# Values and mixing of heads in two halves each, and a new order of work in the step

### What is the reference?

```python
def attn_layer(x, Wqkv, qs, ksc, Wo):
    q, k, v = ...            # x @ Wqkv, 16 heads of 64
    q = l2norm(q) * qs
    k = l2norm(k) * ksc
    q = q * cos * scale + rotate_half(q) * sin * scale
    k = k * cos * inv + rotate_half(k) * sin * inv
    out = local_attention(q, k, v)   # windows of 32, keys of own and previous window, softmax
    return out @ Wo

def ffn_layer(x, g, bln, W1, b1, W2, b2):
    xn = (x - mu) / jnp.sqrt(var + 1e-05) * g + bln
    a, gate = jnp.split(xn @ W1 + b1, 2, -1)
    return a * jax.nn.gelu(gate, approximate=False) @ W2 + b2

for i in range(DEPTH):               # DEPTH = 6
    x = attn_layer(shift_tokens(x), Wqkv[i], q_scale[i], k_scale[i], Wo[i]) + x
    x = ffn_layer(shift_tokens(x), ln_g[i], ln_b[i], W1[i], b1[i], W2[i], b2[i]) + x
```

### Which lines change?

The values products and the mixing of heads are issued as two halves each, both still ended by one signal; in the new order the two halves stand next to each other. The lists of all four engines start at another place in the step. Apart from that turn of the list, the order differs in these places. TensorE: the second half of the value projection stands behind both hidden products and ahead of the transposes of probabilities, where it stood ahead of the hidden products; the second query projection stands ahead of the first transposes of heads. POOL: the table product stands ahead of the additions; the edge copy also; the additions (1,0) stand behind the inverse deviation. DVE: one link of the inverse norm chain is no longer between the first maximum and its differences, the second link stands behind the first reciprocals, and the third behind gated. ACT: the same pieces in the same cyclic order.

```diff
--- before.py
+++ after.py
@@ -779,25 +779,25 @@
                 for s in range(NT + 3):
                     t0, t1, t2, t3 = (tile(s - back) for back in range(4))
                     if t2:
+                        normalise(t2, 0, 0)
                         normalise(t2, 1, 0)
                         normalise(t2, 0, 1)
                         normalise(t2, 1, 1)
-                    if t1:
-                        add_turned(t1, 0, 0)
-                        add_turned(t1, 0, 1)
-                        add_turned(t1, 1, 0)
                     if t0:
                         turn_table(t0)
                     if t3:
+                        edge(t3)
+                    if t1:
+                        add_turned(t1, 0, 0)
+                        add_turned(t1, 0, 1)
+                    if t3:
                         inverse_deviation(t3)
+                    if t1:
+                        add_turned(t1, 1, 0)
                     if t2:
                         probabilities(t2)
                     if t1:
                         add_turned(t1, 1, 1)
-                    if t2:
-                        edge(t2)
-                    if t1:
-                        normalise(t1, 0, 0)
                 pool.wait_ge(end_moments, NOUT)
                 nc.gpsimd.tensor_tensor(end_var[:, :], end_mv[:, :, 1], eps[:, 0:NOUT], ALU.add).then_inc(end_eps, 1)
                 pool.wait_ge(end_eps, 1)
@@ -896,20 +896,13 @@
                     for _ in range(n):
                         turn(bank(GATE_BANK)[:, 0:P], ident)
 
-                def values(t):
-                    wait_shifted(pe, t.index)
-                    wait_halo(pe, t.index)
-                    for part in range(2):
-                        pe.wait_ge(pt_out[part], t.index + 1)
-
-                    after = 2 * min(t.index + 2, NT)
-                    pe.wait_ge(q_turned, after)
-                    pe.wait_ge(q_squared, after)
-                    wait(pe, o_out, per(t, 2, 0))
-                    for h2 in range(PAIRS):
+                def values(t, part):
+                    if part == 0:
+                        values_ready(t)
+                    for h2 in range(4 * part, 4 * part + 4):
                         for parity, val in enumerate((vs[t.buf], vn[t.buf])):
                             for odd in range(2):
-                                h, i = 2 * h2 + odd, 2 * (h2 // 4) + parity
+                                h, i = 2 * h2 + odd, 2 * part + parity
                                 place = h2 * 2 * WIN + parity * WIN
                                 for wi in range(2):
                                     rows = slice(64 * wi, 64 * wi + 64)
@@ -918,16 +911,30 @@
                                         val[rows, h * DH:(h + 1) * DH], pT[rows, odd, i, h2 % 4, :],
                                         start=True, stop=True, skip_group_check=True,
                                         tile_position=(64 * wi, 64 * odd))
-                    last.then_inc(pv_done, 1)
-
-                def mix_heads(t):
-                    weights_ready(t, wo_in, 1)
-                    pe.wait_ge(o_out, per(t, 2, 2))
-                    wait(pe, x_ready, t.index)
-                    for h2 in range(PAIRS):
+                    if part == 1:
+                        last.then_inc(pv_done, 1)
+
+                def values_ready(t):
+                    wait_shifted(pe, t.index)
+                    wait_halo(pe, t.index)
+                    for part in range(2):
+                        pe.wait_ge(pt_out[part], t.index + 1)
+
+                    after = 2 * min(t.index + 2, NT)
+                    pe.wait_ge(q_turned, after)
+                    pe.wait_ge(q_squared, after)
+                    wait(pe, o_out, per(t, 2, 0))
+
+                def mix_heads(t, part):
+                    if part == 0:
+                        weights_ready(t, wo_in, 1)
+                        wait(pe, x_ready, t.index)
+                    pe.wait_ge(o_out, per(t, 2, part + 1))
+                    for h2 in range(4 * part, 4 * part + 4):
                         last = nc.tensor.matmul(bank(LN_BANK)[:, WO_COLS], wo[t.wpar][:, h2, :], oT[:, h2, :],
                                                 start=(h2 == 0), stop=(h2 == PAIRS - 1))
-                    last.then_inc(wo_done, 1)
+                    if part == 1:
+                        last.then_inc(wo_done, 1)
 
                 def turn_middle(t):
 
@@ -958,20 +965,31 @@
                                                 start=True, stop=True)
                     last.then_inc((up_done, gate_done)[part], 1)
 
-                for s in range(NT + 2):
-                    t0, t1, t2 = (tile(s - back) for back in range(3))
+                for s in range(NT + 3):
+                    t0, t1, t2, t3 = (tile(s - back) for back in range(4))
+                    if t3:
+                        hidden(t3, 0)
+                    if t1:
+                        project_values(t1, 1)
+                    if t2:
+                        turn_probabilities(t2, 0)
+                        turn_probabilities(t2, 1)
+                    if t3:
+                        mix_hidden(t3)
+                    if t2:
+                        values(t2, 0)
+                        values(t2, 1)
                     if t0:
                         project_keys(t0, 0)
                         project_keys(t0, 1)
                         project_queries(t0, 0)
+                        project_queries(t0, 1)
                     if t1:
                         turn_heads(t1, 0, 0)
-                    if t0:
-                        project_queries(t0, 1)
-                    if t1:
                         turn_heads(t1, 1, 0)
                     if t2:
-                        mix_heads(t2)
+                        mix_heads(t2, 0)
+                        mix_heads(t2, 1)
                     if t1:
                         turn_heads(t1, 0, 1)
                         turn_heads(t1, 1, 1)
@@ -984,17 +1002,8 @@
                         turn_normalised(t2)
                     if t0:
                         project_values(t0, 0)
-                        project_values(t0, 1)
                     if t2:
                         hidden(t2, 1)
-                        hidden(t2, 0)
-                    if t1:
-                        turn_probabilities(t1, 0)
-                        turn_probabilities(t1, 1)
-                    if t2:
-                        mix_hidden(t2)
-                    if t1:
-                        values(t1)
 
                 for e in range(NOUT):
                     f = tile(NT - NOUT + e)
@@ -1084,22 +1093,8 @@
                                          bank(S_BANK + half).rearrange("p (i g q) -> p i g q", g=4, q=WIN),
                                          ACT.Copy).then_inc(pt_out[half], 1)
 
-                for s in range(NT + 3):
-                    t0, t1, t2, t3 = (tile(s - back) for back in range(4))
-                    if t3:
-                        normalised(t3)
-                    if t2:
-                        exponentials(t2, 0)
-                    if t3:
-                        normalised_out(t3)
-                    if t2:
-                        exponentials(t2, 1)
-                    if t3:
-                        gates(t3)
-                    if t2:
-                        probabilities_out(t2, 0)
-                        probabilities_out(t2, 1)
-                        halo_of_next(t2)
+                for s in range(NT + 2):
+                    t0, t1, t2 = (tile(s - back) for back in range(3))
                     if t1:
                         values_out(t1, 0)
                         values_out(t1, 1)
@@ -1121,6 +1116,20 @@
                         queries_out(t1, 1)
                     if t0:
                         squares(t0, 1, 1)
+                    if t2:
+                        normalised(t2)
+                    if t1:
+                        exponentials(t1, 0)
+                    if t2:
+                        normalised_out(t2)
+                    if t1:
+                        exponentials(t1, 1)
+                    if t2:
+                        gates(t2)
+                    if t1:
+                        probabilities_out(t1, 0)
+                        probabilities_out(t1, 1)
+                        halo_of_next(t1)
 
             @block.vector
             def _(dve):
@@ -1270,10 +1279,17 @@
                 for s in range(NT + 3):
                     t0, t1, t2, t3 = (tile(s - back) for back in range(4))
                     if t2:
+                        maximum(t2, 0)
+                        differences(t2, 0)
+                        maximum(t2, 1)
+                    if t1:
+                        inverse_norm(t1, 0)
+                    if t2:
+                        differences(t2, 1)
                         sums(t2, 0)
                         reciprocals(t2, 0)
                     if t1:
```

(57 more changed lines are left out.)

### What does the profiler show before the change?

The page is one execution under the profiler, slowest core; times in us unless marked ns, Lnnn a source line. Parts: engine busy times, 40 slices in busy tenths (PEclk is TensorE's granted clock), DMA queues, the critical chain, the costliest instruction groups (busy, mean ns, idle before and its releaser), DMA issues.

```text
span 482.5 us, 15995 instructions; the slowest of 8 cores (469.8 to 482.5 us)
## 1 busy us (share of the span) xinstructions
PE 391.6 (81%) x6507; PEld 276.1 (57%) x6507; DVE 347.6 (72%) x827; ACT 266.4 (55%) x485; POOL 267.4 (55%) x338
## 2 busy tenths in 40 slices
PE   5978758869789889799888898987987788898653
PEld 5443555445566666566666565755655555666542
DVE  4129765959698797877978978777786867977523
ACT  1170013534576766757767677475674756767630
POOL 4005755854657558476575584754747465574400
PEclk9589998879999999999999999998999999999995
DMA  6991000110101134033140240421404031010000
GB/s 146 307 284 40 0 1 1 46 46 1 46 1 46 35 102 130 4 91 86 49 132 26 67 129 8 132 63 29 130 5 133 10 81 47 2 46 14 25 2 16
DMA packets 17749, 30.89 MB, mean 64 GB/s; under 512 B 1566, under 2 KB 11308, under 8 KB 17676
## 3 DMA queue, kind: packets, MB, share of 16 engines
q1 hardware_dynamic: 17676, 29.87, 21.5%
HBM read 19.83 MB, written 0.20 MB: 42 GB/s over the span
## 4 chain that ended last, share of the span: by engine, by line
PE 22%; issue 19%; DVE 19%; POOL 11%; ACT 11%; POOLq 0%; DVEq 0%
PE PS L916 7%; POOL kq L745 7%; PE PS L816 5%; DVE kq_sin L1133 4%; ACT L1059 4%; DVE kq L1133 4%; PE PS L885 3%; PE PS L947 3%; DVE u L1223 3%; ACT ge L1059 3%; DVE ss L1151 2%; DVE ex L1200 2%; DVE mx L1194 2%; ACT ex L1053 1%; PE PS L809 1%
## 5 line engine op out<-in xcount | busy, mean ns | idle before, releaser
L745 POOL TENSOR_TENSOR kq<-kq,kq_sin 128x512 f32<-128x512 f32 x76 | 103.3, 1381 | 10.4 <-DVE kq_sin L1133 9.5
L752 POOL TENSOR_TENSOR kq<-kq,inv 128x512 f32<-128x512 f32 x76 | 76.8, 1042 | 25.6 <-DVE inv L1181 25.6
L1133 DVE TENSOR_TENSOR kq<-PS,turn_tab 128x512 f32<-128x512 f32 x76 | 51.8, 682 | 45.7 <-PE PS L816 45.7
L816 PE MATMUL PS<-wkq,XS 128*128 128x512 f32 x152 | 76.3, 627 | 4.7 <-issue 2.4
L1012 ACT ACTIVATE sqr<-PS 128x512 f32<-128x512 f32 x76 | 45.4, 597 | 33.0 <-DVE kq_sin L1133 33.0
L776 POOL TENSOR_TENSOR pn<-ex,er 128x512 f32<-128x512 f32 x19 | 19.8, 1042 | 73.6 <-DVE er L1210 73.6
L1133 DVE TENSOR_TENSOR kq_sin<-PS,turn_tab 128x512 f32<-128x512 f32 x76 | 51.6, 679 | 0.0
L809 PEld LDWEIGHTS PS<-const_sb,kq 128*128 128x128 f32 x304 | 36.0, 141 | 19.9 <-issue 18.2
L1151 DVE TENSOR_REDUCE ss<-sqr 128x16 f32<-128x1024 f32 x38 | 45.7, 1206 | 0.3 <-ACT sqr L1012 0.2
L809 PE MATMUL PS<-const_sb,kq 128*128 128x128 f32 x304 | 42.7, 273 | 0.4 <-POOL kq L752 0.3
L816 PEld LDWEIGHTS PS<-wkq,XS 128*128 128x128 f32 x152 | 27.1, 198 | 27.0 <-issue 25.6
(11 more groups left out here) (142 smaller groups left out, 767.0 us busy)
## 6 DMA issues: line engine op xcount, KB each, us to landing
vs<-vn SPq DMA_DIRECT2D x19, 384.0 KB, 4.1
wkq<-in_Wqkv SPq DMA_DIRECT2D x12, 512.0 KB, 7.0
w_v<-in_Wqkv SPq DMA_DIRECT2D x6, 512.0 KB, 7.0
w_o<-in_Wo SPq DMA_DIRECT2D x6, 512.0 KB, 8.0
vs<-vn SPq DMA_DIRECT2D x18, 128.0 KB, 4.6
w<-in_W SPq DMA_DIRECT2D x6, 341.0 KB, 5.7
scales<-in_turn_scales SPq DMA_DIRECT2D x1, 768.0 KB, 11.1
w<-in_W SPq DMA_DIRECT2D x6, 128.0 KB
```

Source lines behind the costliest of these rows:

```text
L745: nc.gpsimd.tensor_tensor(part, part, head_half(kq_sin, n, j), ALU.add).then_inc((k_sum, q_sum)[n], 1)
L752: nc.gpsimd.tensor_tensor(part, part, by.unsqueeze(2).to_broadcast([P, 8, DH]), ALU.mult).then_inc((k_hat, q_hat)[n], 1)
L816: return nc.tensor.matmul(bank(b), XS[:, t.col:t.col + P], w, start=True, stop=True)
L1133: return nc.vector.tensor_tensor(dst.rearrange("p h (c e) -> p h c e", c=2), src if c == 0 else src[:, :, ::-1, :], tab.unsqueeze(1).to_br ...
```

### How fast was the old version?

| | |
|---|---|
| time, median of 3 runs | 485.06 us (483.62 to 492.68) |
| profiled execution, its own time | 484.25 us |
| its span, slowest core | 482.5 us (cores 469.8 to 482.5) |
| granted TensorE clock of that core | 0.949 |
| TensorE matmuls busy | 391.6 us, 81% |
| VectorE busy | 347.6 us, 72% |
| ScalarE busy | 266.4 us, 55% |
| GpSimd busy | 267.4 us, 55% |

### Faster or slower?

The kernel now needs 1.8% more time.

The kernel became slower: 492.75 us (median of 4 runs, 491.97 to 493.75) against 484.72 us, a ratio of 1.0175 with a 95% interval of 1.0139 to 1.021. The prediction was 486 us in a range of 479 to 493. The median lies inside that range, but the time moved clear of noise by 8 us where 1 us was forecast.

A forecast was written before the change was run, and what follows sets the result against it. The prediction took TensorE to bound the step, through the waits in its list. About plus 2 us from the moved projection and minus 1 us from VectorE summed to plus 1 us: 486 us, range 479 to 493.

The forecast's parts named there:

- The split by itself moves nothing: TensorE: the two new halves are adjacent and consumers still wait for the signal of both, so no time changes.
- The wait grows by 0.94 us and 0.83 us come back behind it: TensorE, ahead of the hidden products: moved projection pays 0.94 us, fills waits of 0.15 and 0.68; about 0.1 us later per step.
- VectorE's 0.05 us per step: VectorE: a 0.17 us link leaves between maximum and differences, partly covering latency; counted 0.05 us per step, 1 us in all.
- GpSimd's moved additions: POOL: the moved additions fall into a wait of 3.54 us and cost nothing.
- the strongest way to be wrong: TensorE ahead of the hidden products: a pause over 1 us per step lets the clock fall to 0.50; seven falls give 498 us.
- The forecast's price of 1.5 to 2 us: TensorE's clock: loss per fall, from three microseconds of work at half clock.
- the seven falls of the forecast: TensorE's clock: seven falls, each losing 1.5 to 2 us, would give 498 us.

### Why was the prediction right in a step and wrong in the time?

The change issues two sets of products in halves and reorders the step; it made the kernel slower by 1.75% (492.75 against 484.72 us). The main cause is one move: the second value projection now stands behind the hidden products of the feed-forward block. That leaves TensorE idle for 1.1 to 1.2 us ahead of them in each step, and with this pause its granted clock falls to half (1.2 GHz) more often and for longer: 14.9 us per core in the 17 main steps instead of 4.7. With that projection alone put back, the ratio to the kernel before was 1.0024 (0.9939 to 1.0108), the mean span of the cores 480.2 us against 480.5, and the time at half clock 3.4 us (2.1 us when run again); with that projection alone moved in the kernel before, the ratio was 1.0114 (1.0043 to 1.0185), the mean span 486.3 us, and the time at half clock 14.9 us.

- "The split by itself moves nothing": held. With the split and the rest of the new order in place, and only the projection back, no loss could be measured (mean span of the cores 480.2 us against 480.5, and 475.9 against 477.8 on a second chip).
- "The wait grows by 0.94 us and 0.83 us come back behind it, so 0.1 us per step, 2 us in all": the mechanism was right and the sum a little high. The wait went from 0.32 to 1.18 us, and the stretch from the hidden products to the second feed-forward product took 4.51 us instead of 4.52. Steps with neither a fall of the clock nor a stall are 19.3 to 19.6 us long in both kernels, so this term is 0.
- VectorE's 0.05 us per step: not seen in the steps' length. GpSimd's moved additions cost nothing, as forecast; its wait for the probabilities' factors shrank from 3.54 to 2.32 us.
- The step that failed: the sum priced the longer pause by what it delays, and left out the clock, a term put at nothing without a reason. The prediction named it only as the strongest way to be wrong (a pause of over 1 us in each step lets the clock fall; seven falls of 1.5 to 2 us each give 498 us), and gave slower by over 2% a chance of 0.13. On the slowest core the falls came: in the main steps and the one behind them it was at half clock for 3.4 us before and for 27.3 us after, and that stretch took 7.3 us longer, of 7.7 us in the span. That is seven more falls of 3.4 us, each for about 1 us (7.3 / 7); the mean of the cores is 4.4 us for 10.2 us more at half clock, or three falls of 1.5 us each. The forecast's price of 1.5 to 2 us was at or above the upper end, and that the slowest core had just the seven falls of the forecast is luck, as the mean was three. It is luck too that 492.75 us still lies in the stated range of 479 to 493 us, as the sum had no term for what happened.
- What the forecast of falls did not see: they do not come evenly. In steps 0, 11, 12 and 14 TensorE stalls for 1.1 to 2.5 us with no visible releaser, in both kernels (two of these 32 stalls are missing in each), and these steps are near 21 us long. With the projection ahead of the hidden products (the kernel before, and the projection put back) a fall in steps 11 and 14 lasted 3.4 us (18 of 18), with it behind them (the changed kernel, and the projection moved alone) mostly 6.8 us (21 of 24). In the steps that hold no such stall the clock fell in none of 264 with the projection ahead, and in 12 of 288 with it behind. With the projection put back in three steps only, those of tiles 0, 11 and 14, the kernel took 485.59 and 487.43 us, and somewhat over half of the lost time was back.

The Trainium skill, page "TensorE: Matmul & The Clock Gate", section "A second HAM failure mode: psum-queue depth-cycling", says that brief idle times between groups of matmuls can let the clock go back and forth between half and full rate, and that the cost is that of these changes. The traces here agree: 14.9 against 4.7 us at half clock, with TensorE busy for 81% of the span in both kernels.

The stalls are waits for instructions, as far as the traces can tell: each of 240 such stalls of over 1 us, over all cores of eight profiled executions, ended 1.2 to 1.7 us after a packet of 16 KB of instructions had landed. They stand at the same counts of matmuls before and after (839, 4329, 4830 and 5326), and moved when 8 transposes or one long product were added to each step. The Trainium skill, page "Runtime: NRT & Kernel Launch", section "Instruction fetch mechanics", says that an engine's instructions are fetched in blocks while it executes and that this is mostly hidden. The traces agree with both: of 48 packets in the steps of core 0 of the kernel before, four came with a stall of over 1 us.

Open: why the fall is twice as long with the projection behind. A second pause right behind the stall is the usual picture (1.2 us of it in step 11 of the slowest core), but it is not needed: in two cores of the changed kernel, and in all eight with one long product in the pause of each step, a fall of 6.8 us came behind a stall with at most 0.6 us of pause. Open too is a clean test of the idle time alone: both fillings of the pause also moved the stalls.

### What carries over to other kernels?

Where an engine's waits are exchanged for one longer wait of about the same sum, the data flow cost nothing here, yet TensorE's clock did: look at the granted clock in each step of the trace, and above all at steps that already hold a long stall. Keep useful work (here a projection of 0.94 us) behind a stall and ahead of the next pause. When instructions are added or taken away, look where the stalls without a releaser have gone: in cores' mean span one long product of 0.94 us in each step gained 2.8 us on the kernel before, as three stalls went and one came, and eight short transposes of about the same sum lost 9.3 us, with stalls in four to seven steps of each core. These two runs do not show that few instructions are the better filling: where the stalls fall is in part luck.

### What did the runs show of the hardware that was not expected?

- The clock fell to half in pieces of 3.4 us or twice that, in the main steps of the kernels before and after, where no pause of TensorE was longer than about 2.5 us.
- TensorE stalled 1.0 to 2.9 us (once 4.1) at a few places of a straight list of instructions, with no releaser in the trace, and each of the 240 such stalls ended 1.2 to 1.7 us after a packet of 16 KB of instructions had landed. In the kernel before, such stalls and what came with them lengthened steps 11, 12 and 14 by 5.5 us in sum, and one added product per step took them out of these steps and put one into step 17.
- A fall of 3.4 us cost 1 to 1.6 us, not half of its length in full: 19.3 to 20.9 us in step 13, 19.6 to 21.1 us in step 15.
